# Decay differences from block-diagonal rows, and carried states multiplied head by head

### What is the reference?

```python
H, P, G, S = (32, 64, 8, 32)                 # heads, head width, groups, state size
dt = softplus(dt + dt_bias)
a = exp(dt * -exp(A_log))                     # decay of each head and token
db = dt[..., None, None] * x[..., None] * Bh[:, :, :, None, :]
states = lax.associative_scan(combine, (a, db), axis=1)[1]    # s[t] = a[t] * s[t-1] + db[t]
y = einsum('blhps,blhs->blhp', states, Ch) + D_param[None, None, :, None] * x
y = y.reshape(Bb, Ll, D_SSM) * silu(z)
...                                           # norm of each group, then W_out
x = x + ssm(xn) + experts(xn)
```

### Which lines change?

`diff` no longer adds a mask matmul and a selecting matmul for each head. SyncE copies the three bf16 parts of each head's decay sums, 3 partitions of 128 columns, to a buffer where row 3h+k holds them in head h's columns and zeros elsewhere; 64 fixed rows under them hold -32768 on a diagonal. Four matmuls of 76 rows, 64 outputs and 256 columns (two halves of tokens each way) then give four heads at once. There are four such buffers, and four small transfers fill one for each step. The parts are stored head by head, part by part. The state is kept in two buffers in turn, and `carried` multiplies it head by head (32 rows, 64 outputs) with no `spread`. The loads of `w_z` and `w_out` are cut in four and placed among the small transfers.

```diff
+KD = 3 * 4 + HALF
+OUT_AT = (12, 14, 15, 16)
...
+            def rows_of_sums(s):
+                q, g = divmod(s, G)
+                if s >= RB:
+                    sp.wait_ge(a_full.sem, a_full.at(("diff", s - RB)))
+                for h in range(4):
+                    sp.dma_start(by_head[s % RB][3 * h:3 * h + 3, span(h)],
+                                 cumb[3 * (4 * g + h):3 * (4 * g + h + 1), span(q)]).then_inc(s_by_head[s % RB], 16)
...
+            sp.wait_ge(d_done.sem, d_done.at("cum"))
+            for s in range(RB):
+                rows_of_sums(s)
...
             sp.wait_ge(s_silu.sem, s_silu.at(NCONV - 1))
...
+            for b in range(2):
+                rows_of_c(0, b)
+            sp.wait_ge(d_full.sem, d_full.at(("up", NF - 1)))
+            z_piece(0)
+            z_piece(1)
+            for s in range(RB, Q * G):
+                rows_of_sums(s)
+                if s == RB:
+                    z_piece(2)
+                if s == RB + 1:
+                    z_piece(3)
...
+                if s in OUT_AT:
+                    o = 4 * OUT_AT.index(s)
+                    sp.dma_start(wo_flat[:, o * D:(o + 4) * D], w_out[:, o * D:(o + 4) * D]).then_inc(s_raw_out, 16)
+                if s >= 9 and (s - 9) % 4 == 0 and (s - 9) // 4 < 2 * (Q - 1):
+                    q, b = divmod((s - 9) // 4, 2)
+                    rows_of_c(q + 1, b)
...
             def diff(s):
 
-                q, g = divmod(s, G)
-                b = a_slot(("diff", s))
-                for h in range(4):
-                    mm(b[:, span(h)], identb, maskneg, start=True, stop=False, skip_group_check=True)
-                    last = mm(b[:, span(h)], sel[H][:, 4 * g + h:4 * g + h + 1].broadcast_to([96, P]), cumb[:, span(q)],
-                              start=False, stop=True, skip_group_check=True)
+                b = a_slot(("diff", s))[:, :].rearrange("p (h e i) -> p h e i", h=4, e=2)
+                pe.wait_ge(s_by_head[s % RB], 4 * 16 * (s // RB + 1))
+                rows = by_head[s % RB].rearrange("p (h e i) -> p h e i", h=4, e=2)
+                for e, w in enumerate([[on_diagonal, below], [above, on_diagonal]]):
+                    for to in range(2):
+                        last = mm(b[HALF * to:HALF * (to + 1), :, e, :], w[to], rows[:, :, e, :], start=True, stop=True,
+                                  skip_group_check=True)
                 last.then_inc(a_full.sem, 1)
...
                 for k in range(2):
-                    for pr in range(2):
-                        rows = slice(2 * S * pr, 2 * S * (pr + 1))
-                        mm(banks[pr][:, span(k)], sbd[rows, g + k, pr * P:(pr + 1) * P], crep[rows, g + k, :], start=k == 0,
-                           stop=False, skip_group_check=True)
+                    for h in (0, 2, 1, 3):
+                        rows = slice(S * h, S * (h + 1))
+                        e = h % 2
+                        mm(banks[h // 2][HP * e:HP * (e + 1), span(k)], sc[q % 2][rows, g + k, :], crep[rows, g + k, :],
+                           start=k == 0, stop=False, skip_group_check=True)
...
-            def spread(q, b):
...
-                gp.tensor_tensor(sbd[:, 4 * b:4 * b + 4, :].rearrange("p g (h w) -> p g h w", h=4),
...
             def split3(src, n):
 
                 parts, left = parts_of[n], left_of[n]
-                link(v.tensor_copy(parts[:, :, 0, :], src))
...
+                link(v.tensor_copy(parts[:, :, :, 0], src))
...
             def new_states(q):
 
                 dve.wait_ge(a_done.sem, a_done.at(("E", q, 1)))
-                dve.wait_ge(s_sbd.sem, s_sbd.at((q - 1, 1)))
-                link(v.tensor_tensor(sc[:, :, :], sc[:, :, :], eb[:, :, P - 1:P].broadcast_to([P, G, HP]), ALU.mult))
+                old, new = [sc[(q + k) % 2][:, :, :] for k in range(2)]
+                link(v.tensor_tensor(new, old, eb[:, :, P - 1:P].broadcast_to([P, G, HP]), ALU.mult))
```

More of the change, by code:

```diff
@@ L65 @@
 RACC = 8
+RB = 4
+HALF = P // 2
+KD = 3 * 4 + HALF
 LOW_X_ON_DVE = 4
@@ L225, in banks_in_turn, with layer_program @@
     return bank_of, before
-def layer_program(nc, x, w_x, w_z, w_small, w_gu, w_out, w_down, par, rows, constf, constb, picks, heads, c_rows, out):
+def layer_program(nc, x, w_x, w_z, w_small, w_gu, w_out, w_down, par, rows, constf, constb, picks, heads, tri, c_rows, out):
     ctx = ExitStack()
@@ L272, in layer_program @@
         cb = sb("cb", [P, constb.shape[1]], BF16)
-        identb, maskneg = cb[:, 0:P], cb[:, P:2 * P]
-        o = 2 * P
+        identb = cb[:, 0:P]
+        on_diagonal, above, below = [cb[0:KD, P + k * HALF:P + (k + 1) * HALF] for k in range(3)]
+        o = P + 3 * HALF
         KB = 3 * H
         sel = {}
-        for n in (H, E + 1):
+        for n in (E + 1,):
             sel[n] = cb[0:KB, o:o + n]
@@ L302, in layer_program @@
         hist = sb("hist", [P, NCONV, TAPS - 1], F32)
-        sc = sb("sc", [P, G, HP], F32)
+        sc = [sb("sc", [P, G, HP], F32)]
         Q2 = 2 * Q
@@ L334, in layer_program @@
         sbd_flat = arena[:, 0:G * 4 * HP]
-        sbd = sbd_flat.rearrange("p (g c) -> p g c", g=G)
+        sc.append(sbd_flat[:, 0:G * HP].rearrange("p (g w) -> p g w", g=G))
         at = [G * 4 * HP]
@@ L354, in layer_program @@
         high = at[0]
-        scan_diag = arena[:, high - P:high]
+        scan_diag = late[:, 0:P]
         xld_flat = [arena[:, low_hin + 2 * TT:high], arena[:, ARENA - Q * D:ARENA]]
@@ L372, in layer_program @@
         pick = early(len(MIXED) * P // 2).bitcast(BF16)[0:KB, :].rearrange("p (n m) -> p n m", n=len(MIXED))
-        parts_of = {n: early(Q * 3 * n // 2).bitcast(BF16).rearrange("p (q k n) -> p q k n", q=Q, k=3) for n in (H, E + 1)}
+        parts_of = {n: early(Q * 3 * n // 2).bitcast(BF16).rearrange("p (q n k) -> p q n k", q=Q, k=3) for n in (H, E + 1)}
         left_of = {n: early(Q * n).rearrange("p (q n) -> p q n", q=Q) for n in (H, E + 1)}
@@ L385, in layer_program @@
         lb = [carve(4 * P) for _ in range(2)] + more[0:2]
-        mb = [carve(4 * P) for _ in range(2)] + more[2:4]
+        mb = [carve(4 * P) for _ in range(4)]
+        assert at[0] <= high
+        rows_flat = late[:, more_at + 2 * TT:more_at + 4 * TT].bitcast(BF16)[0:KD, :]
+        by_head = [rows_flat[:, k * TT:(k + 1) * TT] for k in range(RB)]
         at[0] = high
@@ L506, in layer_program @@
         s_crow = sem("s_crow")
+        s_tri = sem("s_tri")
+        s_by_head = [sem(f"s_by_head{k}") for k in range(RB)]
         s_crep = [sem(f"s_crep{b}") for b in range(2)]
@@ L512, in layer_program @@
         s_m = Signal(sem("s_m"), list(range(Q * G)))
-        s_sbd = Signal(sem("s_sbd"), [(q, b) for q in range(-1, Q - 1) for b in range(2)])
         s_gate = Signal(sem("s_gate"), list(range(Z_AHEAD)))
@@ L575, in _ @@
             sp.wait_ge(s_crow, 16)
-            sp.wait_ge(s_silu.sem, s_silu.at(NCONV - 1))
[L577 to L580, removed]
-                    for h in range(4):
[L582 to L586, removed]
+            def rows_of_sums(s):
[5 more added lines that the diff above has]
+                                 cumb[3 * (4 * g + h):3 * (4 * g + h + 1), span(q)]).then_inc(s_by_head[s % RB], 16)
@@ new lines, in _, with rows_of_c @@
+            sp.wait_ge(a_full.sem, a_full.at(("pu", NPREV - 1)))
+            sp.dma_start(rows_flat, tri.bitcast(BF16)).then_inc(s_tri, 16)
+            sp.wait_ge(s_tri, 16)
+            sp.wait_ge(d_done.sem, d_done.at("cum"))
+            for s in range(RB):
+                rows_of_sums(s)
+            def rows_of_c(q, b):
+                if q:
+                    sp.wait_ge(d_full.sem, d_full.at(("y", G * (q - 1) + 4 * b + 3)))
+                for h in range(4):
+                    sp.dma_start(crep[S * h:S * (h + 1), 4 * b:4 * b + 4, :],
+                                 c_rows[b].rearrange("(r s) t -> s r t", s=S)[:, :, span(q)]).then_inc(s_crep[b], 16)
@@ new lines, in z_piece @@
+            def z_piece(i):
+                sp.dma_start(raw_z[i], cut(w_z, PIECES[WZ])[i]).then_inc(s_raw[WZ], 16)
+            sp.wait_ge(s_silu.sem, s_silu.at(NCONV - 1))
+            for b in range(2):
[9 more added lines that the diff above has]
+                    z_piece(3)
+                if s == RB + 3:
@@ L587, in _ @@
                     sp.wait_ge(s_down.sem, s_down.at((NF - 1, KC - 1)))
                     sp.dma_start(total, x[1]).then_inc(s_residual, 16)
-                if q == 1:
-                    sp.dma_start(wo_flat, w_out).then_inc(s_raw_out, 16)
+                if s in OUT_AT:
[4 more added lines that the diff above has]
+                    rows_of_c(q + 1, b)
@@ L743, in turn_parts @@
                 for q in range(Q):
-                    last = mm(b[0:3 * n, span(q)], parts_of[n][:, q, :, :].rearrange("p k n -> p (k n)"), identb,
+                    last = mm(b[0:3 * n, span(q)], parts_of[n][:, q, :, :].rearrange("p n k -> p (n k)"), identb,
                               start=True, stop=True)
```

(56 more changed lines are left out.)

### Where does the old version spend its time?

How to read it: one execution, slowest core, us unless ns; L and a number is a source line. 1 busy time by engine, 2 the same in 40 slices (tenths; PEclk the granted TensorE clock), 3 DMA queues, 4 the chain that set the end, 5 groups by cost and what they waited for, 6 DMA issues and landing times.

```text
span 327.4 us, 6344 instructions; the slowest of 8 cores (325.5 to 327.4 us)
## 1 busy us (share of the span) xinstructions
PE 289.2 (88%) x2423; PEld 186.5 (57%) x2423; DVE 252.4 (77%) x467; ACT 205.8 (63%) x387; POOL 120.0 (37%) x121
## 2 busy tenths in 40 slices
PE   0639796997489999999999979999998999999995
PEld 0526772563235555454444435898886786547884
DVE  2168968989988697899999953868999676975443
ACT  1165442897958996996969335658885768963000
POOL 2034030053524104232916315465795740531300
PEclk9978758999979999999999979999999999999999
DMA  6998800000000000010000028225721110000001
GB/s 168 308 332 282 268 8 0 0 2 1 0 0 3 2 0 3 1 66 0 2 0 1 0 56 254 81 32 102 222 35 22 15 34 0 2 0 1 2 0 64
DMA packets 8157, 19.41 MB, mean 59 GB/s; under 512 B 1024, under 2 KB 5728, under 8 KB 7232
## 3 DMA queue, kind: packets, MB, share of 16 engines
q1 hardware_dynamic: 8128, 19.01, 20.1%
HBM read 17.96 MB, written 1.05 MB: 58 GB/s over the span
## 4 chain that ended last, share of the span: by engine, by line
PE 53%; DVE 27%; ACT 7%; issue 7%; DMA 3%; POOL 1%; SPq 0%; DVEq 0%; ACTq 0%; POOLq 0%
DVE late L1595 11%; PE bank L1021 9%; PE bank L615 6%; PE bank L616 6%; PE bank L617 6%; PE bank L877 4%; DVE arena L1595 4%; DMA xbc<-w_x 3%; PE bank L862 3%; DVE arena L1692 2%; PE bank L652 2%; PE bank L665 2%; PE bank L810 2%; DVE gu_l L1495 2%; PE bank L829 2%
## 5 line engine op out<-in xcount | busy, mean ns | idle before, releaser
L1595 DVE SCALAR_TENSOR_TENSOR late<-arena,parm,late 128x512 f32<-128x512 f32 x42 | 32.3, 817 | 3.3 <-ACT late L1080 3.3
L1595 DVE SCALAR_TENSOR_TENSOR arena<-arena,parm 128x512 f32<-128x512 f32 x45 | 33.3, 786 | 1.1 <-ACT late L1080 1.1
L615 PE MATMUL bank<-xh,gu_h 128*128 128x512 f16 (+1 forms) x68 | 27.3, 402 | 1.8 <-DVE gu_l L1495 1.6
L1079 ACT ACTIVATE arena<-bank,ev_bias,ev_scale 128x512 f32<-128x512 f32 x29 | 22.7, 782 | 9.1 <-PE bank L617 9.1
L1021 PE MATMUL bank<-gu_l,xbc 128*128 128x256 f32 x128 | 28.2, 380 | 0.0
L616 PE MATMUL bank<-xl,gu_h 128*128 128x512 f16 (+1 forms) x68 | 27.1, 399 | 0.0
L617 PE MATMUL bank<-xh,gu_l 128*128 128x512 f16 (+1 forms) x68 | 26.8, 394 | 0.0
L1021 PEld LDWEIGHTS bank<-gu_l,xbc 128*128 128x128 f32 x128 | 24.2, 190 | 4.1 <-DVE wd_l L1826 0.8
L1345 POOL TENSOR_TENSOR late<-arena,late 128x512 f16<-128x512 f32 x8 | 14.5, 1810 | 30.1 <-ACT late L1143 30.1
L1795 DVE SCALAR_TENSOR_TENSOR xbc<-xbc,parm,bank 128x128 f32<-128x128 f32 x64 | 19.2, 341 | 7.6 <-PE bank L877 7.6
L1826 DVE SCALAR_TENSOR_TENSOR wd_l<-bank,gv,wd_l 128x256 f32<-128x256 f32 x32 | 14.0, 479 | 13.7 <-PE bank L1021 12.9
(11 more groups left out here) (258 smaller groups left out, 806.3 us busy)
## 6 DMA issues: line engine op xcount, KB each, us to landing
xbc<-w_x SPq DMA_DIRECT2D x4, 640.0 KB, 11.2
xbc<-w_down SPq DMA_DIRECT2D x1, 2176.0 KB, 10.6
arena<-c_rows SPq DMA_DIRECT2D x32, 64.0 KB, 2.8
gu_h<-w_z SPq DMA_DIRECT2D x1, 2048.0 KB, 10.5
gu_l<-w_out SPq DMA_DIRECT2D x1, 2048.0 KB, 11.5
xbc<-w_gu SPq DMA_DIRECT2D x1, 1152.0 KB, 23.7
arena<-x SPq DMA_DIRECT2D x2, 512.0 KB, 8.9
xbc<-w_gu SPq DMA_DIRECT2D x1, 1024.0 KB, 15.1
```

Source lines behind the costliest of these rows:

```text
L615: mm(o, wh, rh, start=start, stop=False)
L1079: fn(u[n % RU][:, TAPS - 1:UW], b[:, :], ACT.Identity, bias=ev_bias[:, j:j + 1], scale=ev_scale[:, j:j + 1])
L1595: ins = v.scalar_tensor_tensor(a, uu[:, j:j + TT], w, a, ALU.mult, ALU.add)
```

### How fast was the old version?

| | |
|---|---|
| time, median of 3 runs | 329.33 us (329.11 to 329.36) |
| profiled execution, span of the slowest core | 327.4 us |
| spans of the eight cores | 325.5 to 327.4 us |
| TensorE matmuls / weight loads, busy | 289.2 / 186.5 us |
| VectorE, ScalarE, GpSimd busy | 252.4, 205.8, 120.0 us |
| chain that ended last | TensorE 53%, VectorE 27%, ScalarE 7%, DMA 3%, GpSimd 1% |
| DMA | 19.41 MB, 8157 packets |

### What happened to the run time?

The kernel now needs 5.6% more time.

With the change the kernel takes 348.02 us (median, from 347.27 us), against 329.3 us before: a ratio of 1.0564, 95% interval 1.0549 to 1.0578. It is 18.7 us slower. One of its four runs took 361.58 us, in a slower state with a lower granted clock on the cores of one die; the medians in this document are over all runs, the ratios over the fast ones. The profiled execution spans 346.2 us on its slowest core, core 5; the span before was 327.4 us.

The account below looks back on a forecast made before the run. It took TensorE to bound most of the stage from about 205 to 281 us. Savings of 7.5 us on TensorE and 1 us from GpSimd, half lost to ScalarE and VectorE, gave 329.3 - 4.3 = 325.0 us, between 319 and 334 us.

Parts of the forecast that it names:

- the price of a small issue: On SyncE's queue: 0.40 us for each small transfer, so 45 us for the 112 that follow the first sixteen.
- strongest way to the other side: SyncE's queue: small issues cost 0.55 us, last difference some 5 us later, time 334 us; slower by over 0.2%: chance 0.26.
- The sum of the queue: SyncE's issues: 45 us small transfers, 13 us copies of C, 4 us others; 62 us from about 198 us.
- TensorE's saving: Decay differences on TensorE: half-width matmuls run two at a time, saving 0.47 us a pair of steps, 7.5 us for sixteen.
- The carried product: On TensorE: keeps its work, only cut finer, so nothing was counted for it.
- GpSimd's spreads: GpSimd loses eight spreads, so part of TensorE's wait between 240 and 250 us goes: 1 us.
- half of its saving: ScalarE and VectorE keep all their work; where they set the pace, half of the 8.5 us is lost.

### Why was the prediction wrong?

**The forecast.** It was 325.0 us, within 319 to 334 us, so faster by 4.3 us; the kernel became slower by 18.7 us, to 348.0 us.

**The main cause.** SyncE's queue issues the transfers of the decay sums, four a step, one after the other. Each takes 0.64 us and a gap of 0.045 us, because it goes from SBUF to SBUF. The queue became the slowest part of the scan: with the copies of C 12.9 us for four steps, 3.2 us a step, where the kernel before had needed 2.4 us, (278.40 - 205.65) / 30 from the first carried product to the last. TensorE stood idle 14.8 us for these transfers. With these transfers alone read from a copy in DRAM, the same four a step of the same rows and bytes, an issue fell to 0.33 us, the idle time was gone and the kernel took 321.39 us. With one transfer a step, also from DRAM, it took 327.61 us; with the differences made as before and no such transfer 325.39 us. With the transfers kept and the carried product put back as it was, it stayed at 348.7 us.

**The step that failed: the price of a small issue.** The prediction took 0.40 us, near one issue of the output weights at 0.43 us, which put the end of the queue at 260 us, ahead of TensorE's need, and for its strongest way to the other side 0.55 us, from the copies of C. It measured 0.64 us, 0.685 us with its gap. Both rows that it went by have one end in DRAM and one in SBUF; the trace before had no transfer from SBUF to SBUF, and the prediction did not say that its new ones were of that kind. The trace before did have dearer issues than 0.55 us, even from DRAM to SBUF, near its start (start, duration, line):

```profile
4.24 0.70 SPq L559 DMA_DIRECT2D row<-rows  x1
5.73 0.71 SPq L561 DMA_DIRECT2D wsm<-w_small  x1
```

The sum of the queue was otherwise sound. With the measured price, 112 x 0.685 = 77 us, 24 copies of C at 0.47 us = 11 us and nine others at 0.5 us = 4 us make 92 us. Started at 198 us the queue ends near 290 us, and it did at 292.2 us (286.72 + 5.47). The strongest way to the other side had 79 us and a loss of 5 us in the same sum; 13 us more of queue give a loss of 18 us, and 18.7 us were measured. So the mechanism was named as a rival, and the term was mis-sized.

The Trainium skill, page "DMA: Bandwidth & Descriptors", section "Issuing engines are not separate DMA queues", calls the time to initiate a DMA "usually small relative to the DMA itself". One issue here, 0.64 us against 1.67 us from its end to landing, is not very small, and 128 of them, each with its gap, hold the one queue for some 87 us. The page "Perfetto Trace Analysis" of the Trainium skill, section "What 'DMA-bound' means", names the sequencer's track filled with DMA slices as a limit of its own; by that, the trace agrees: sixteen issues fill 10.93 us but for gaps of about 0.045 us.

**The slower clock: it came with the waits, and seems to be little of the loss.** It was not foreseen. TensorE's granted clock was 1.00 between 220 and 260 us before, on all cores, and had averages down to 0.66 in stretches of 10 us after, once TensorE had gaps of 2.33 us; matmuls of the `within` product rose from 279 to 317 ns on average. With the transfers from DRAM it was 1.00 again. How much of the 18.7 us this is was not tried by itself, but two things speak for a small share. SyncE's queue waited for TensorE only 1.1 us in all, so in the scan it was the queue that held the pace. And the cores can be compared by the time from the copy of C to DRAM to the first store of the output: the five whose clock averaged 0.87 from 220 to 260 us took 196.6 to 197.8 us, the two at 0.74 and 0.75 took 199.1 and 198.0 us, and all cores before took 179.3 to 180.2 us. So 0.12 of the clock went with 1 to 2 us.

**TensorE's saving: right in kind, and about half of it arrives.** The prediction held that matmuls writing the two halves of the output partitions run side by side, and reckoned 0.46 us for the eight of a pair of steps. In the kernel that reads the rows from DRAM eight of them are followed by the carried product after 0.56 to 0.66 us, against 1.03 us (219.79 to 220.82) for the sixteen before. The carried product before, and then both lines in the kernel with the rows from DRAM:

```profile
220.82 0.72 PE L862 MATMUL bank<-arena 64*128 64x128 f32 x8
```

```profile
200.01 0.63 PE L865 MATMUL bank<-late,cb 76*64 76x256 bf16 x8
200.57 0.67 PE L912 MATMUL bank<-arena,sc 32*64 32x128 f32 x16
```

That is some 0.4 us a pair, 6 to 7.5 us for sixteen pairs. The stretch from the first to the last carried product took 71.9 us with the old differences (and the rest of the change) and 68.8 us with the new ones from DRAM: 3.1 us arrive. Where the rest may go, one stretch of the same kernel shows (its length, then busy times of TensorE, its weight loads, VectorE, ScalarE and GpSimd, and the granted clock):

```profile
230.00:240.00 10.00, 8.80 (x118) 6.42 (x117) 10.00 (x18) 9.12 (x26) 5.36 (x4) 1.00 0.12 33
```

VectorE is busy all 10 us and ScalarE 9.12 us, while TensorE has room. The prediction gave up half of its saving to these two engines. That came near, by luck: it was worked out from no row.

**The carried product: right.** It was to cost nothing more. Sixteen matmuls of 32 rows and 64 outputs took 0.67 us, the eight larger ones before 0.71 us.

**GpSimd's spreads: undersized.** The prediction took 1 us for dropping them, from a wait near 240 us. All of the change but the differences gave 4.4 us (325.39 us against 329.77 us), and most of it lies before the scan. With the 3.1 us above it accounts for 7.5 of the 7.7 us that the kernel gained once its rows came from DRAM. The first two spreads stood between two pieces of the experts' hidden layer. GpSimd before, and then with the old differences and no spread:

```profile
154.35 1.57 POOL L1345 TENSOR_TENSOR arena<-arena 128x512 f16<-128x512 f32 x1 [3.94 <-ACT arena L1143]
155.88 4.64 POOL L1354 TENSOR_TENSOR arena<-sc,cf 128x1024 f32<-128x1024 f32 x2
160.48 1.60 POOL L1345 TENSOR_TENSOR late<-arena,late 128x512 f16<-128x512 f32 x1
```

```profile
154.78 1.56 POOL L1384 TENSOR_TENSOR arena<-arena 128x512 f16<-128x512 f32 x1 [3.94 <-ACT arena L1182]
159.84 1.31 POOL L1384 TENSOR_TENSOR late<-arena,late 128x512 f16<-128x512 f32 x1 [3.49 <-ACT late L1182]
```

Piece follows piece after 5.06 us in place of 6.13 us, 1.1 us sooner. Counted from the copy of C to DRAM, the lead was 1.3 us at about 190 us. There TensorE before waited 2.82 us for VectorE and ran the next matmuls 0.43 us apart, at half its clock; without the spreads it waited 1.47 us and they were 0.215 us apart. Before, and then with the old differences and no spread:

```profile
190.42 0.63 PE L829 MATMUL bank<-cf,xbc 128*128 128x128 f32 x4 [2.82 <-DVE arena L1692]
190.98 0.63 PE L615 MATMUL bank<-xh,gu_h 128*64 128x512 f16 x1
191.41 0.63 PE L616 MATMUL bank<-xl,gu_h 128*64 128x512 f16 x1
```

```profile
189.51 0.63 PE L864 MATMUL bank<-cf,xbc 128*128 128x128 f32 x4 [1.47 <-DVE arena L1714]
190.31 0.38 PE L651 MATMUL bank<-xl,gu_h 128*64 128x512 f16 x1
190.53 0.38 PE L652 MATMUL bank<-xh,gu_l 128*64 128x512 f16 x1
```

At the first carried product the lead was 3.0 us, and the scan itself was 0.9 us shorter. With the spreads put back and the small transfers kept, the wait was 2.82 us again and the matmuls 0.43 us apart, and SyncE's first small issue came 40.29 us after the copy of C in place of 38.95 us: so these losses go with the spreads and not with another part of the change. That the shorter wait is what kept the clock up is read from the order of events, and was not tried by itself.

### What carries over to other kernels?

When a change moves work to many small transfers, count the issues of each queue as one counts an engine's time: number times price, against the pace of the loop that they feed. Take the price from a transfer with the same kind of source and target; if none is in the trace, the range has to be wide. If the queue sets the pace, try another place for the source: here a copy of 96 rows to DRAM, made once, turned a loss of 18.7 us into a gain of 7.7 us. Fewer and larger transfers did not do better: one a step, which needed 16 more issues to lay the rows out in DRAM, took 327.61 us against 321.39 us. Fewer transfers straight from SBUF, and issuing a part of them from another engine's queue, were not tried.

### What did the runs show that was not expected?

- In the scan the price of an issue on SyncE's queue went with where its two ends lay more than with its size. SBUF to SBUF: 0.640 us for 3 rows of 256 bytes, 0.714 us for 12. DRAM to SBUF: 0.332 us for 3 such rows, about 0.43 us for 64 KB of C rows. SBUF to DRAM: 0.32 us for 96 rows. DRAM to DRAM: 0.61 us for 24 rows of 256 bytes. The ends are not all of it: near the start of the kernel before, issues from DRAM to SBUF took 0.70 us for 64 KB and 0.71 us for 41 KB. What in the queue makes the difference was not tried.
- The Trainium skill, page "DMA: Bandwidth & Descriptors", section "Why a DMA increments its semaphore by 16 and not by 1", says that where a DMA of a hardware queue (HWDGE) uses fewer than 16 DMA engines, the issuing sequencer writes the remaining increments itself. That made twelve rows look cheaper to issue than three. With four transfers of twelve rows a step they were dearer, 0.714 against 0.640 us, and three rows from DRAM took 0.332 us. By the measurement those increments are not the bulk of the 0.64 us.
- Cores differ before the scan: in one execution of the kernel before, the copy of C to DRAM was issued between 141.14 and 143.70 us. A difference between traces is better read from there than from the start: from that issue to the first store of the output all cores before took 179.3 to 180.2 us, with the change 196.6 to 199.1 us, with the old differences 174.6 to 176.5 us, with the sums from DRAM 171.4 to 172.8 us.
